# Overflow pieces of a spline graph convolution: rounds of 128 pieces instead of 256

**Profiler page.** One profiled execution on the slowest core, in us unless ns is written; L12 is line 12 of the kernel. 1 busy time (PEld: TensorE's weight loads), 2 busy tenths in 40 slices (PEclk: granted clock), 3 DMA queues, 4 the chain that ended last, 5 costly groups with the idle time before them and its releaser, 6 DMA issues. The chain is left out here.

```text
span 3813.7 us, 63165 instructions
## 1 busy us (share of the span) xinstructions
PE 2273.1 (60%) x20687; PEld 1920.6 (50%) x20687; DVE 1785.7 (47%) x5129; ACT 1548.0 (41%) x2872; POOL 2125.8 (56%) x2229
## 2 busy tenths in 40 slices
PE   1165544444441598376777776776665656666676
PEld 1154544444441596254545545455554556565676
DVE  9974444444441665324333333322223565555565
ACT  1133322322320111235453555465552545555675
POOL 0037777777777331577777666477761734434342
PEclk9976656656655567689999999998886788888888
DMA  2000000000000100222222112122221100000010
GB/s 81 0 2 3 3 3 3 3 3 3 3 3 3 40 0 0 60 46 48 51 43 44 46 42 45 31 53 49 48 51 12 30 14 20 20 14 14 17 28 10
DMA packets 98899, 94.53 MB, mean 25 GB/s; under 512 B 72851, under 2 KB 74542, under 8 KB 98602
## 3 DMA queue, kind: packets, MB, share of 16 engines
q0 software_dynamic: 64960, 48.28, 7.7%
q1 hardware_dynamic: 33634, 43.11, 3.8%
q10 hardware_dynamic: 260, 2.56, 0.2%
HBM read 69.08 MB, written 25.13 MB: 25 GB/s over the span
## 5 line engine op out<-in xcount | busy, mean ns | idle before, releaser
L546 POOL DMA_INDIRECT slots<-record,slot_i x784 | 761.5, 971 | 481.1 <-issue 246.9
L1322 POOL DMA_INDIRECT feattwo<-table,index x800 | 792.6, 991 | 257.4 <-issue 237.5
L1258 PE MATMUL agg_pstwo<-aparttwo,basistwo 128*125 128x256 f32 x1600 | 459.1, 443 | 339.1 <-ACT aparttwo L1199 278.5
L1258 PEld LDWEIGHTS agg_pstwo<-aparttwo,basistwo 128*125 128x125 f32 x1600 | 339.7, 221 | 455.2 <-issue 397.3
L416 PE MATMUL row_bc<-ident,col_row 128*128 128x128 f32 x791 | 163.6, 371 | 441.8 <-ACT col_lo_b L388 440.5
L1111 DVE TENSOR_TENSOR basistwo<-hat01two,uptwo 128x500 f32<-128x500 f32 x200 | 134.8, 683 | 542.3 <-PE agg_pstwo L1258 541.5
L416 PEld LDWEIGHTS row_bc<-ident,col_row 128*128 128x128 f32 x791 | 136.6, 202 | 446.8 <-issue 446.0
L1199 ACT COPY aparttwo<-feattwo 32x256 f32<-32x256 f32 x800 | 320.9, 401 | 9.5
L387 ACT COPY col_row<-row 128x7 f32 (+1 forms) x113 | 22.3, 197 | 700.9 <-DVE junk L479 654.1
L1819 PE MATMUL agg_ps<-apart,basis 128*125 128x128 f32 x1600 | 225.6, 305 | 121.9 <-DVE basis L1628 121.4
L1266 PE MATMUL rows_pstwo<-aggtwo,wttwo 125*64 125x128 f32 x4992 | 283.8, 273 | 23.9 <-ACT aggtwo L1207 15.5
(11 more groups left out here) (302 smaller groups left out, 4366.1 us busy)
## 6 DMA issues: line engine op xcount, KB each, us to landing
feattwo<-table,index POOLq DMA_INDIRECT x800, 2.5
x_slots<-x_part SPq DMA_DIRECT2D x25, 512.0 KB, 2.8
feat<-x_slots SPq DMA_DIRECT2D x25, 512.0 KB, 3.6
slots<-record,slot_i POOLq DMA_INDIRECT x784, 2.1
slots<-zeros SPq DMA_DIRECT2D x1, 5544.0 KB, 21.8
t_col<-t_nodes,t_index POOLq DMA_INDIRECT x208
rec<-slots SPq DMA_DIRECT2D x12, 224.0 KB, 2.5
wttwo<-in_L_gnn_stn_w ACTq DMA_DIRECT2D x1, 2000.0 KB
```

The costliest lines, as they stand in the source:

```text
L546: pool.indirect_dma_start(slots, bass.IndirectOffsetOnAxis(ap=slot_i[:, u, j:j + 1], axis=0), record[:, u, j, :], None).then_inc(sent[u], 16)
L1258: last = nc.tensor.matmul(agg_ps[:K, i % 2, j * NQ * F:(j + 1) * NQ * F], basis[:, i % R, j, :], apart[:, i % R, j].rearrange("p q f -> p ...
L1322: pool.indirect_dma_start(feat[:, u, j, :], None, table, bass.IndirectOffsetOnAxis(ap=index[:, u, j:j + 1], axis=0)).then_inc(came[u][j * ...
```

**Old kernel.**

| what | value |
|---|---|
| profiled execution | 3815.48 us, span 3813.7 us |
| busy: PE, DVE, ACT, POOL | 2273.1, 1785.7, 1548.0, 2125.8 us |
| mean granted TensorE clock | 0.793 |
| layer two, copies to `blocks` (one per pair, one for the lone block) | 13, first at 1668.4 us, last at 2878.3 us |
| layer two, 800 gathers `feattwo` on POOL | 792.6 us busy, 257.4 us idle before them |
| layer two, POOL waiting for `aparttwo` (a free feature buffer) | 89.1 us in 5 waits |
| last layer, copies to `blocks` | 13, first at 3019.0 us, last at 3796.7 us |

**Reference program.**

```python
def spline_basis(pseudo):                       # degree 1, KS = 5, K = 125
    pos = pseudo * (KS - 1)
    i0 = clip(floor(pos), 0, KS - 2)
    frac = pos - i0
    ...
def spline_conv(x, row, col, basis, idx, W, b):
    z = einsum('ni,kio->nko', x, W).reshape(N * K, Fout)
    gathered = z[col[:, None] * K + idx]
    msg = einsum('es,eso->eo', basis, gathered)
    out = segment_sum(msg, row, num_segments=N)
    deg = segment_sum(ones_like(msg[:, 0]), row, num_segments=N)
    return out / maximum(deg, 1.0)[:, None] + b
...
h = elu(spline_conv(ones((N, 1)), row, col, basis, idx, stn1_w, stn1_b))
h = elu(spline_conv(h, row, col, basis, idx, stn2_w, stn2_b))
h = elu(h @ stn3_w + stn3_b)
t = h @ stn4_w + stn4_b
new_pseudo = clip(pseudo + t[col] - t[row], 0.0, 1.0)
basis2, idx2 = spline_basis(new_pseudo)
out = layernorm(x + spline_conv(x, row, col, basis2, idx2, conv_w, conv_b))
```

**Modification.** A round now holds one overflow block (128 pieces, 8 tiles), and one round stands behind each pair. `weigh` and the turn of a round, and those of the lone block, are cut into two halves of 64 columns each that go to two halves of the output partitions. The rounds get buffers of their own (`up_o`, `hat01_o`, `basis_o`), so two waits ahead of them go. `LATER`, the number of turns in the loop after the lone block, is 86 instead of 38 and its inner loop has 43 turns instead of 19. In the last layer the groups stand behind units 0 to 5, and `prepare` for the next pair stands ahead of the round. The first layer still takes two overflow blocks at a time.

```diff
-RT = 2 * OT
-ROUNDS = -(-(EP * ET // MQ) // (2 * P))
-LATER = 38
+ROUNDS = -(-(EP * ET // MQ) // P)
+LATER = ROUNDS - PAIRS
...
-            t = ch.did(nc.vector.tensor_scalar(rounds[:, :], hi_sum[:, NT - 1:NT], 1.0, float(2 * P - 1), ALU.max, ALU.add))
+            t = ch.did(nc.vector.tensor_scalar(rounds[:, :], hi_sum[:, NT - 1:NT], 1.0, float(P - 1), ALU.max, ALU.add))
...
# conv and last_conv, TensorE
-            def weigh(count):
+            def weigh(lone):
                 for f in range(F):
-                    for u in range(count):
-                        last = nc.tensor.matmul(rows_ps[u * F:(u + 1) * F, 0:P], wt[:, f * F:(f + 1) * F], agg[:, f, u],
+                    for u in range(2):
+                        of = agg[:, f, 0, u * (P // 2):(u + 1) * (P // 2)] if lone else agg[:, f, u]
+                        last = nc.tensor.matmul(rows_ps[u * F:(u + 1) * F, 0:P // 2 if lone else P], wt[:, f * F:(f + 1) * F], of,
                                                 start=(f == 0), stop=(f == F - 1))
...
+            def turn(lone):
+                if not lone:
+                    return nc.tensor.transpose(turned_ps[:, 0:2 * F], rows_t[:, :], ident[:, :])
+                for u in range(2):
+                    k = slice(u * F, (u + 1) * F)
+                    last = nc.tensor.matmul(turned_ps[u * (P // 2):(u + 1) * (P // 2), 0:F], rows_t[k, 0:P // 2], ident[k, k],
+                                            start=True, stop=True)
+                return last
...
             def over_round(o):
-                for j in range(RT):
+                for j in range(OT):
...
-                weigh(2).then_inc(o_rows_ready, 1)
+                weigh(True).then_inc(o_rows_ready, 1)
...
-                for u in range(2):
-                    hold(pe, o_spread, o * 2 + u + 1, held["pe"])
-                    for b0, b1 in banks:
-                        last = nc.tensor.matmul(add_ps[:, b0 * F:b1 * F], hot_o[:, u, :],
-                                                spread[:, b0:b1, :].rearrange("p t f -> p (t f)"), start=(u == 0), stop=(u == 1))
-                    last.then_inc(o_add_done, 1)
+                hold(pe, o_spread, o + 1, held["pe"])
+                for b0, b1 in banks:
+                    last = nc.tensor.matmul(add_ps[:, b0 * F:b1 * F], hot_o[:, :],
+                                            spread[:, b0:b1, :].rearrange("p t f -> p (t f)"), start=True, stop=True)
+                last.then_inc(o_add_done, 1)
...
-            rows(PAIRS, 1)
-            each_round(pe, used, PAIRS, LATER, 19, over_round)
+            rows(PAIRS, True)
+            each_round(pe, used, PAIRS, LATER, LATER // 2, over_round)
# last_conv, VectorE
                 for i in range(U):
                     dve.wait_ge(unit_done, it * U + i + 1)
-                    cross(basis[:, i % R], slice(i * UT, (i + 1) * UT), UT).then_inc(basis_ready, 1)
-                    if i > FIRST:
-                        mask_group(it + 1, i - FIRST - 1)
-                t = mask_group(it + 1, G - 1)
+                    cross(basis[:, i % R], slice(i * UT, (i + 1) * UT), UT, up, hat01).then_inc(basis_ready, 1)
+                    if i < G:
+                        t = mask_group(it + 1, i)
                 ch.need(t)
-                move(it + 1)
+                t = move(it + 1)
+                dve.wait_ge(basis_ready, it * U + U)
+                ch.need(t)
+                prepare(ch, moved[:, :, :], PAIR, bass.ds(it * PAIR + PAIR, PAIR), up, down, hat01)
                 with dve.If(it < used):
-                    dve.wait_ge(unit_done, it * U + U + R)
                     over_round(it)
```

More of the change, by code:

```diff
@@ L32 @@
 OT = P // NM
-RT = 2 * OT
-ROUNDS = -(-(EP * ET // MQ) // (2 * P))
-LATER = 38
[L36 to L39, removed]
+ROUNDS = -(-(EP * ET // MQ) // P)
+LATER = ROUNDS - PAIRS
+ST = BASE + ROUNDS * OT
+assert E <= EP * ET and (EP * ET - E) // SPREAD < Q and ROUNDS % 2 == 0 and PAIRS < ROUNDS
 W = 7
@@ L125, in spline_net @@
         with ExitStack() as c1:
-            over = sb("over_rows", [P, OVB, FH], F32, c1)
+            over = sb("over_rows", [P, ROUNDS, FH], F32, c1)
             first_layer(nc, sb, ps, sem, held, locals())
@@ L584, in used_rounds, with each_round @@
     return eng.value_load(rounds[0:1, 0:1], min_val=1, max_val=ROUNDS)
-def each_round(eng, used, first, count, inner, body):
-    with eng.Fori(0, count // inner) as a, eng.If(a * inner + first < used):
-        with eng.Fori(0, inner) as b, eng.If(a * inner + b + first < used):
+def each_round(eng, used, first, count, inner, body, per=1):
+    with eng.Fori(0, count // inner) as a, eng.If(a * (inner * per) + first * per < used):
+        with eng.Fori(0, inner) as b, eng.If(a * (inner * per) + b * per + first * per < used):
             body(a * inner + b + first)
@@ L643, in load @@
                 hold(sp, rec_in, (o + LOADS + 1) * 16, held["sp"])
-            each_round(sp, used_rounds(sp, rounds), 0, ROUNDS, 7, load)
+            each_round(sp, used_rounds(sp, rounds), 0, ROUNDS // 2, 7, load, 2)
             sp.dma_start(g["wt3"][:, :], g["w3"]).then_inc(small_in, 16)
@@ L741, in over_round @@
                 hold(dve, *t, held["dve"])
-            each_round(dve, used_rounds(dve, rounds), 0, ROUNDS, 7, over_round)
+            each_round(dve, used_rounds(dve, rounds), 0, ROUNDS // 2, 7, over_round, 2)
             ch = Chain(nc.vector, dve_ov)
@@ L781, in over_round @@
                     spread(o + LOADS, o * 2 + (NT + u), (NT + u) % 2, u, OT, of_mini, NM)
-            each_round(pool, used_rounds(pool, rounds), 0, ROUNDS, 7, over_round)
+            each_round(pool, used_rounds(pool, rounds), 0, ROUNDS // 2, 7, over_round, 2)
         @block.tensor
@@ L829, in over_round @@
                     weigh(o * 2 + (NT + u), (NT + u) % 2)
-            each_round(pe, used_rounds(pe, rounds), 0, ROUNDS, 7, over_round)
+            each_round(pe, used_rounds(pe, rounds), 0, ROUNDS // 2, 7, over_round, 2)
         @block.scalar
@@ L911, in over_round @@
                     spread_tile(u, o * 2 + u, s_spread)
-            each_round(dve, used_rounds(dve, rounds), 1, ROUNDS - 1, 8, over_round)
+            each_round(dve, used_rounds(dve, rounds), 1, ROUNDS // 2 - 1, 8, over_round, 2)
             dve.wait_ge(s_added, 3)
@@ L935, in over_round @@
                     add_tile(u, False, False)
-            each_round(pe, used_rounds(pe, rounds), 1, ROUNDS - 1, 8, over_round)
+            each_round(pe, used_rounds(pe, rounds), 1, ROUNDS // 2 - 1, 8, over_round, 2)
             pe.wait_ge(s_spread_last, 1)
@@ L1076, in conv @@
         came = [[sem(f"came{u}_{h}_{name}") for h in range(PARTS)] for u in range(2)]
-        o_came = [sem(f"o_came{h}_{name}") for h in range(PARTS)]
-        index, index_o = sb("index", [P, 2, TPB], I32, c), sb("index_o", [P, RT], I32, c)
-        x_part, x_part_o = sb("x_part", [P, TPB, FIN], F32, c), sb("x_part_o", [P, RT, FIN], F32, c)
+        O_PARTS = 2
+        o_came = [sem(f"o_came{h}_{name}") for h in range(O_PARTS)]
+        index, index_o = sb("index", [P, 2, TPB], I32, c), sb("index_o", [P, OT], I32, c)
+        x_part, x_part_o = sb("x_part", [P, TPB, FIN], F32, c), sb("x_part_o", [P, OT, FIN], F32, c)
         x_ready, x_free, x_stored, index_ready = [sem(n) for n in ("x_ready", "x_free", "x_stored", "index_ready")]
@@ L1129, in over_round @@
-                och.need(t)
-                for j in range(RT):
[L1131 to L1136, removed]
+                och.did(nc.vector.tensor_tensor(hat01_o[:, :, :].rearrange("p t (a b) -> p t a b", a=KS),
+                                                up_o[:, :, 0, :].unsqueeze(3).to_broadcast([P, OT, KS, KS]),
+                                                up_o[:, :, 1, :].unsqueeze(2).to_broadcast([P, OT, KS, KS]),
+                                                ALU.mult))
@@ L1208, in half, with rows @@
                                    agg_ps[:K, i % 2, :].rearrange("p (t q f) -> p f q t", t=UT, q=NQ)).then_inc(unit_copied, 1)
-            def rows(it, count):
+            def rows(it, lone):
+                n = P // 2 if lone else P
                 hold(act, rows_ready, it + 1, held["act"])
-                nc.scalar.copy(rows_t[:count * F, :], rows_ps[:count * F, 0:P]).then_inc(rows_copied, 1)
+                nc.scalar.copy(rows_t[:, 0:n], rows_ps[:2 * F, 0:n]).then_inc(rows_copied, 1)
                 hold(act, turned, it + 1, held["act"])
-                nc.scalar.copy(blocks[:, bass.ds(it * 2, count), 0:F],
-                               turned_ps[:, 0:count * F].rearrange("p (t f) -> p t f", t=count))
+                if lone:
+                    nc.scalar.copy(blocks[:, it * 2, 0:F], turned_ps[:, 0:F])
+                else:
+                    nc.scalar.copy(blocks[:, bass.ds(it * 2, 2), 0:F], turned_ps[:, 0:2 * F].rearrange("p (t f) -> p t f", t=2))
             def over_round(o):
[L1220 to L1223, removed]
```

(113 more changed lines are left out.)

165 lines of the change are left out of this document (75 added, 90 removed).

**Outcome.** New time over old: 1.0721, so slower.

The kernel after takes 4090.64 us (median of 4 runs, 4084.7 to 4093.01) against 3815.16 us (4 runs, 3812.86 to 3816.3): 1.0721 times as long, 95% interval 1.0702 to 1.0739, or 275.5 us more. The forecast was 3872 us. Thirteen rounds are used, as forecast.

The account below looks back on a forecast made before the run. It took layer two's pairs to be bound by the chain (101 us) and the last layer by a 67 us period. Terms -5 + 37 + 30 gave +62 us; it predicted 3872 us, range 3825 to 3920, slower by over 0.2% at 0.84.

Parts of the forecast that it names:

- The step that failed: Last layer, pair's first matmul to weighing: only +3 us, for groups moved onto ScalarE's path ahead of its last units.
- a period of 67 us between pairs: Last layer with small rounds: 67 us per pair against 80.8 and 44.8 before, +18 us over twelve pairs.
- The term for ScalarE: Last layer: the pair's groups move onto ScalarE's path ahead of its last units, +3 us.
- Skipped turns of the later loop: Later loop now entered: 42 turns skipped per layer at 0.3 to 0.4 us, 15 us per layer, 30 in all.
- It was forecast at -5 us: Layer two: shorter pairs with rounds, longer pairs without and lone block, thirteenth round +28; sum about -5 us.
- The mechanism: Layer two: seven pairs of 121 us become 20 shorter; five at the gathers' pace and the lone block lengthen some 110.
- The period was taken as 101 us: Layer two: with a round the chain needs 101 us, against about 80 for pairs without one.
- 80.8 and 44.8 us: Last layer: the forecast's pair periods before the change, set against 67 us after.
- 28 us for a small round in layer two: Layer two: half the tiles 10, `weigh` at half the columns 9, one addition 9; 28 us against 48.5.
- 4.5 us for the `weigh` of a small round in the last layer: Last layer: a small round's `weigh` takes 4.5 us, 7.2 before at twice the columns.
- where 37 were forecast: Last layer without skipped turns: +37 us in the sum, with thirteenth round 22 and split lone `weigh` 3.
- the forecast's +62: Whole kernel: -5 for layer two, +37 for the last layer, +30 for skipped turns, +62 us.

**Why the prediction was wrong.**

**The main cause.** In the last layer VectorE makes the basis of each unit (an eighth of a pair), TensorE multiplies with it and then fetches a group of rows for the next pair, and VectorE masks what was fetched. Before, the masking stood one unit behind its fetch in VectorE's order: the fetch of a group behind unit i on TensorE, its masking behind the basis of unit i+1. The change took that distance away: VectorE now masks group i directly behind the basis of unit i. That masking waits for the fetch that TensorE issues behind the matmuls of unit i, and the basis of unit i+1 stands behind the masking. So each step is a closed ring: 1.73 us from the start of the basis to the unit's matmuls, 2.26 to the fetch, 1.06 to the masking, 1.69 for masking and sum, together the 6.74 us at which units follow. Before, the next basis was ready when TensorE came to it, and ScalarE set the pace with four operations (1.11 + 1.15 + 1.63 + 1.01 = 4.90 us). From a pair's first matmul to its weighing it takes 53.4 us in place of 31.6. Over the 12 pairs that is 643 us against 381, 262 us more: the size of the whole loss of 275.5. With the masking alone put one unit later, the kernel after took 3863.3 instead of 4090.6 us; with the groups alone moved in the kernel before, and their masking put directly behind the basis, that one took 4070.2 instead of 3815.8.

**The step that failed.** For the stretch from a pair's first matmul to its weighing the forecast had one term, 3 us a pair for the groups that move onto ScalarE's path, and so a period of 67 us between pairs. VectorE's maskings in that stretch had no price at all: the forecast did not ask which of them waits for an operation that itself waits for the basis. The term for ScalarE was right: with the masking one unit later the stretch took 34.3 us, 2.6 more than before, and the pairs followed at 66.1 us. The measured period was 85.3. Over twelve pairs this step is wrong by some 226 us (262 against 36).

**The clock.** Part of the 21.8 us that a pair loses here is a slower TensorE, as a consequence. The mean granted clock in the stretch was 0.82, against 0.91 before; some units' matmuls took 3.75 us and not 1.98, at a granted clock of 0.50, which is the 1.2 instead of the 2.4 GHz level, and the ring steps in which they fell took 8.2 to 9.4 us instead of 6.74. Summed over one pair that is 6.6 us. TensorE was busy 31.5 of the 53.4 us there and waited 3.5 us ahead of each of the first seven units, against 26.5 busy of 31.6 before. With the masking one unit later the granted clock there was 0.95 and the stretch within 3 us of the old one, so the clock did not fall on its own. The page "TensorE: Matmul & The Clock Gate" of the Trainium skill says, under "Loop structure matters more than you think", that the loop nest decides whether matmuls stay at the higher clock; these traces agree (0.95 against 0.82 with the same matmuls and only VectorE's order changed).

**Skipped turns of the later loop.** That the loop is entered for the thirteenth round and its other turns skipped was foreseen, its price was not: 0.35 us a turn was taken from a gap of VectorE between pairs, 30 us in all. With the loops shortened the kernel took 63.0 us less, and the idle time behind each layer fell by 29.8 and 29.9 us for 40 turns, 0.74 to 0.75 us a turn. What ends that idle time is TensorE's sequencer, and no gap of TensorE had been read for the price. The term was right in kind and half its size. The page "Advanced Engine Details and Errata" of the Trainium skill, section "Control Flow Timing", gives about 51 ns for a branch and about 108 ns for a compare-and-branch; as an estimate, two of each would be 0.32 us a turn, less than half of what was measured here, so the measurement decides.

**Layer two.** It was forecast at -5 us with the thirteenth round and without the skipped turns; with them shortened and the masking put right it was 27.5 us faster. The mechanism held: the seven pairs with rounds were limited by the chain (120 to 122 us each, with GpSimd waiting 89.1 us in all), and the others, most at 83 to 85 us, by GpSimd's gathers; with a small round at each pair both are nearly even (10.7 us of waits). The period was taken as 101 us and was 99.2, in which the split weighing took 7.7 us and not 9; over eleven periods the difference is 20 us.

**The forecast's own sums.** In the last layer the periods before were put at 80.8 and 44.8 us, about 1 us less than the traces show (81.8 with a round, 45.7 without). By the forecast's own numbers twelve periods of 67 us would add 14 us and not 18, and by the measured ones 3. In layer two its terms add up to -2 us and not -5. And 62 us on 3814 are 3876, not the 3872 that was stated. None of this touches the cause.

**What was right, and what only looks so.** Right were the 13 rounds, and nearly so 28 us for a small round in layer two (28.6), 4.5 us for the `weigh` of a small round in the last layer (3.8), and the 33 us that a period of 67 leaves beside a stretch of 30.6 and 3 us, between a pair's weighing and the next pair's first matmul (32.0, in place of 50.2 with a round and 14.2 without). But the rest of the forecast did not hold in its sign. With both faults mended the last layer was 13 us longer than before, where 37 were forecast, and layer two 27.5 us shorter: 3799.9 us in all, 0.4% faster than before. The forecast's sum without its 30 us for skipped turns would be 3846 (3814 + 32), so the kernel would have been called slower where it was a little faster. The 24 us in the last layer lie in the periods: twelve at the measured 66.2 us come to some 7 us less than the seven and five before, where 18 us more were forecast.

The account from the forecast's +62 to the +277.6 us between the two profiled executions: the ring +226, the skipped turns +33, layer two -22, the rest of the last layer -17, the stretch ahead of layer two -5.

**What to carry to other kernels.**

Before moving a producer's work earlier in an in-order engine's list, go once around the circle: what does it wait for, does that wait for something this same engine issues only afterwards? A masking, a reduction or a copy that waits for another engine must stand behind the next thing that other engine needs; one line of order was worth 227 us here. When work is moved, keep the distance in the lists between what one engine issues and what the other does with it, not only the place of each. And a loop of skipped turns is not free (0.74 us a turn here, on the engine that the next stage waited for). The loop here tests whole groups of 43 turns first; smaller groups would leave fewer turns to skip one by one and still cover the worst input, but that was not run.

**What the runs showed of the hardware that was not expected.**

A skipped turn (a test and the loop's end) cost 0.74 us in layer two and 0.75 us in the last layer, although the skipped body on TensorE holds about twice as many weighing matmuls in layer two as in the last layer (256 records against 128): the price did not grow with the body. What inside a turn takes that time was not tried.

Splitting a weighing over two halves of the output partitions paid where there was one half before: the lone block's weighing in the last layer went from 7.15 us for 64 records of 128 columns to 3.77 us for 128 records of 64 columns, that is 112 ns against 29 ns a record. Both ran at a granted clock of 1.0. Half the columns alone would give 56. The other factor of two is also seen in the pair's weighing, whose neighbouring records go to different halves: 56 ns a record at 128 columns (7.18 us for 128 records). The three figures fit if such neighbours run side by side; no run tested that by itself. The timelines of the kernel before and of the kernel after:

```profile
3788.66 7.15 PE L1827 MATMUL out_ps<-agg,wt_last 125*32 125x128 f32 x64 [1.19 <-ACT agg L1733]
```
```profile
4016.20 3.77 PE L1826 MATMUL out_ps<-agg,wt_last 125*32 125x64 f32 x128 [1.19 <-ACT agg L1729]
```
